# Issuing the store of the experts' last-slot rows from ScalarE's queue

**Trace summary.** The page is one execution under the profiler, slowest core; times in us unless marked ns, Lnnn a source line. Parts: engine busy times, 40 slices in busy tenths (PEclk is TensorE's granted clock), DMA queues, the critical chain, the costliest instruction groups (busy, mean ns, idle before and its releaser), DMA issues.

```text
span 1244.3 us, 20310 instructions
## 1 busy us (share of the span) xinstructions
PE 992.2 (80%) x7268; PEld 641.1 (52%) x7268; DVE 520.0 (42%) x1575; ACT 739.2 (59%) x982; POOL 409.6 (33%) x404
## 2 busy tenths in 40 slices
PE   5888787887888888877717999945787674999978
PEld 3543233332345455444316999932444443999966
DVE  7772711454212342430522333347876740333325
ACT  3588999999999999999102444414453300444420
POOL 0000000001230034055122556620288884566550
PEclk9999888988999999999667999966799876999987
DMA  9991000000110012000686999648132524999948
GB/s 352 394 392 69 1 1 1 18 1 17 49 55 29 1 49 74 10 14 3 196 221 172 289 290 288 144 135 267 62 125 108 174 56 116 267 296 283 264 56 329
DMA packets 94948, 176.21 MB, mean 142 GB/s; under 512 B 13134, under 2 KB 46895, under 8 KB 94848
## 3 DMA queue, kind: packets, MB, share of 16 engines
q1 hardware_dynamic: 57904, 130.02, 31.3%
q0 software_dynamic: 23616, 28.44, 10.8%
q10 hardware_dynamic: 13328, 16.45, 4.8%
HBM read 107.30 MB, written 83.72 MB: 154 GB/s over the span
## 4 chain that ended last, share of the span: by engine, by line
PE 28%; POOL 10%; DMA 4%; SPq 3%; issue 3%; DVE 2%; DVEq 1%; ACT 0%; POOLq 0%; ACTq 0%
PE PS L1465 14%; PE PS L1476 9%; POOL expert_in L335 7%; POOL pause L343 2%; PE PS L1452 2%; SPq L1261 2%; SPq L1262 1%; PE PS L1521 1%; PE PS L1505 1%; DMA expert_in<-lrow 1%; DMA spare_space<-expert_out 1%; DMA XE<-expert_in 1%; PE PS L1554 1%; DMA expert_out<-ob,yidx 1%; POOL expert_out L1351 0%
## 5 line engine op out<-in xcount | busy, mean ns | idle before, releaser
L335 POOL DMA_INDIRECT expert_in<-xp,didx x192 | 192.8, 1004 | 617.9 <-ACT PR L779 495.1
L774 ACT ACTIVATE PR<-PS 128x1024 f32<-128x1024 f32 (+3 forms) x312 | 277.1, 963 | 29.2 <-PE PS L643 13.7
L779 ACT ACTIVATE PR<-PR 128x2048 f32<-128x2048 f32 (+3 forms) x156 | 274.5, 1762 | 0.0
L1351 POOL DMA_INDIRECT expert_out<-ob,yidx x128 | 180.6, 1411 | 168.7 <-ACT ob L1663 125.8
L663 PE MATMUL PS<-PR,V 128*32 128x512 f32 (+3 forms) x768 | 96.0, 574 | 41.0 <-ACT PR L779 40.8
L1910 DVE SCALAR_TENSOR_TENSOR gta<-gth,PS 88x192 f32<-88x192 f32 x128 | 44.8, 350 | 193.1 <-ACT gth L1653 193.1
L643 PE MATMUL PS<-QT,KT 96*128 96x512 bf16 (+3 forms) x384 | 104.0, 364 | 12.2 <-ACT PR L774 9.4
L1653 ACT ACTIVATE gth<-PS 88x192 f32<-88x192 f32 x128 | 41.9, 327 | 107.1 <-PE PS L1465 107.1
L1663 ACT ACTIVATE ob<-PS,wslot 96x256 f32<-96x256 f32 x128 | 60.2, 470 | 61.8 <-PE PS L1476 59.5
L1465 PEld LDWEIGHTS PS<-XT,spare_space 128*88 128x88 f32 x960 | 92.0, 163 | 8.8 <-issue 2.6
L1465 PE MATMUL PS<-XT,spare_space 128*88 128x96 f32 x960 | 93.1, 253 | 2.1 <-ACT XT L1644 1.1
(11 more groups left out here) (271 smaller groups left out, 1535.0 us busy)
## 6 DMA issues: line engine op xcount, KB each, us to landing
spare_space<-in_wgu SPq DMA_DIRECT2D x60, 352.0 KB
expert_out<-zero SPq DMA_DIRECT2D x2, 8256.0 KB, 51.0
expert_in<-zero SPq DMA_DIRECT2D x2, 7776.0 KB, 39.6
XE<-expert_in ACTq DMA_DIRECT2D x32, 486.0 KB, 9.9
WGU<-in_wgu SPq DMA_DIRECT2D x44, 352.0 KB
spare_space<-expert_out SPq DMA_DIRECT2D x24, 512.0 KB, 6.2
spare_space<-in_wd SPq DMA_DIRECT2D x60, 176.0 KB
shared_space<-in_wgu SPq DMA_DIRECT2D x24, 352.0 KB
```

The lines of the kernel that those rows point to most:

```text
L335: pool.indirect_dma_start(out=buf_d[f], out_offset=bass.IndirectOffsetOnAxis(ap=didx[b][:, r, j:j + 1], axis=0), in_=xp[b][:, r, :], in_of ...
L774: act.activation(PR[:, n % 3, 2 * pr:2 * pr + 2, cols(v, s):CW], PS[:, S0 + 2 * pr:S0 + 2 * pr + 2, cols(v, s):CW], ACT.Tanh, scale=1.0 / ...
L779: act.activation(PR[:, n % 3, :, lo:CW], PR[:, n % 3, :, lo:CW], ACT.Exp, scale=SOFT_CAP).then_inc(exp_done, 1)
L1351: pool.indirect_dma_start(out=y_d[f], out_offset=bass.IndirectOffsetOnAxis(ap=yidx[:, n % 4, j:j + 1], axis=0), in_=ob[:, i % EU, :], in_o ...
```

**Starting point.**

- time, median of 3 runs (lowest to highest): 1242.32 us (1238.23 to 1243.95)
- the profiled execution: its time, its span: 1246.5 us, 1244.3 us
- granted TensorE clock, mean: 0.901 of full speed
- busy: PE, ACT, DVE, POOL: 80%, 59%, 42%, 33% of the span
- SyncE's queue: bytes, share of 16 DMA engines: 130.02 MB, 31.3%
- ScalarE's queue: bytes, share: 16.45 MB, 4.8%
- 600 to 620 us: PE busy, DMA: 15.12 us, 277 GB/s
- 620 to 640 us: PE busy, DMA: 6.99 us, 235 GB/s
- 640 to 660 us: PE busy, DMA: 0.00 us, 181 GB/s
- 660 to 680 us: PE busy, DMA: 18.43 us, 156 GB/s

**Computes.**

```python
x = x + attention(layernorm(x))
x = x + ffn(layernorm(x))          # routed stage 0
x = x + recurrence(layernorm(x))
x = x + ffn(layernorm(x))          # routed stage 1

def ffn(x):                        # E=64 experts, TOP_K=6, CAPACITY C=96, M=176
    topk_w, topk_i = route(x)
    flat = topk_i.reshape(-1)
    pos = ...                      # running count of the tokens of each expert
    slot = flat * C + jnp.minimum(pos, C - 1)
    buf = jnp.zeros((E * C, H)).at[slot].set(x[tok]).reshape(E, C, H)
    g, u = einsum(buf, Wg), einsum(buf, Wu)
    out = einsum(silu(g) * u, Wd).reshape(E * C, H)
    y = jnp.sum(out[slot].reshape(T, K, H) * topk_w[..., None], axis=1)
    return y + shared(x)
```

**Patch.** In both routed stages the wait for `lrow` and the store of it leave SyncE's program and stand in ScalarE's, ahead of its waits for the scatters. All else is as before.

```diff
-            def last_slots(f):
-                sp.wait_ge(last_rows, 16 * (f + 1))
-                sp.dma_start(buf_d[f].rearrange("(e s) c -> e s c", s=CAP)[:, CAP - 1, :], lrow[:]).then_inc(last_stored, 16)
-
...
             first_spare2(0)
-            last_slots(0)
             experts(0)
...
             first_spare2(1)
-            last_slots(1)
             experts(1)
...
+                act.wait_ge(last_rows, 16 * (f + 1))
+                act.dma_start(buf_d[f].rearrange("(e s) c -> e s c", s=CAP)[:, CAP - 1, :], lrow[:]).then_inc(last_stored, 16)
                 for b in range(NXP):
                     act.wait_ge(dispatched[b], 16 * CT * TOPK * chunks_in(b, NC * (f + 1)))
                 act.wait_ge(last_stored, 16 * (f + 1))
```

**After the run.** Change in run time: -0.54%.

The kernel with the change takes 1236.21 us (median of 5 runs, 1230.75 to 1239.21), the kernel before 1242.32 us (also 5 runs, 1238.23 to 1243.95). The ratio is 0.9946, 95% interval 0.9920 to 0.9972: 3.5 to 9.9 us are gained, 6.1 us by the medians.

The account below looks back on a forecast made before the run. The prediction took stage 0's start to be bound by the last-slot store, then the input load; TensorE starting at about 650 instead of 660.5 gains 10.5 us, stage 1 nothing: 1242.3 - 10.5, about 1232 us, range 1227 to 1238.

Parts of the forecast that it names:

- The store decides in stage 0, and nothing is at stake in stage 1: Start of each routed stage: the store ends stage 0's wait, the last scatter stage 1's (1045.2 us); nothing gained there.
- The store, issued at 632.8, lands at about 641; the scatter comes level and caps the gain: Stage 0: ScalarE issues 10 us earlier on an empty queue; 81 KB takes 7 to 9 us; last scatter lands by 640.5.
- The way to no gain that the prediction named: Stage 0: poor DMA share, store and input load 11 to 13 us each, start at 657, weights delayed; 1240 us.
- The input load grows from 4.1 to 8.5 us, as weights still stream: Stage 0: the 486 KB input load goes at 641 and takes 8.5 us under ending weight traffic, against 4.10 quiet.
- TensorE starts at about 650 instead of 660.5: 10.5 us gained: Start of stage 0's experts: TensorE, idle from 640 to 660, begins at about 650 instead of 660.5, gaining 10.5 us.
- The expert stage moves forward as a whole: Behind the start of stage 0: the expert stage is a chain of matmuls and moves forward as a whole.
- The sum: Whole kernel: 1242.3 - 10.5, about 1232 us.
- the stated range: Whole kernel: predicted 1232 us, range 1227 to 1238 us.
- A chance of 0.84 for more than 0.5%: Whole kernel: chance 0.84 of faster by over 0.5%, 0.13 within 0.5%, 0.03 slower.

**Why the prediction was right in its mechanism and too large in its size.**

The main cause of the outcome: in stage 0 the 81 KB store of the last-slot rows held up the loading of the first expert inputs. On SyncE it was issued at 642.8 us, behind the weight loads in its program, and then took 13.4 us behind them in its queue. From ScalarE it was issued at 633.0 and took 6.3 us (7.6 in a second trace), so that the last scatter, landing just after it, ends the wait. With the store moved in stage 0 alone the kernel took 1235.84 us, with it moved in stage 1 alone 1242.8 us, and without any store in stage 0 1235.73 us, against 1236.21 for the whole change and 1241 to 1242 us before. The gain is thus all in stage 0, and leaving the store out gains no more.

- **The store decides in stage 0, and nothing is at stake in stage 1.** Right. With the store moved in stage 1 alone the ratio was 1.0006 (0.9986 to 1.0026).
- **The store, issued at 632.8, lands at about 641; the scatter comes level and caps the gain.** Right, with the store a little faster than priced: issued at 633.02, it took 6.3 us and not 7 to 9 and landed at 639.3, the scatter at 639.8. The way to no gain that the prediction named, store and input load of 11 to 13 us each on a poorly served queue, did not come about: the store took 6.3 and 7.6 us in two traces, and the load alone came near, with 10.4 and 11.4 us. That a queue of its own was needed was shown by issuing the store just as early on SyncE's queue: it took 13.8 us, and the time did not move (1240.79 us, ratio 0.9991, 0.9968 to 1.0015). The Trainium skill, "DMA: Bandwidth & Descriptors", section "Queues, rings and completion order", has each DMA engine take turns between the queues that have work for it, and the trace agrees: 6.3 us on the nearly empty queue, 13.8 us behind the weights.
- **The input load grows from 4.1 to 8.5 us, as weights still stream.** Right in kind, too small: 10.4 us with the change, 11.4 with the store moved in stage 0 alone. The 8.5 were set below the 11.4 us of a 512 KB store under load because the traffic was to be ending; but the DMA engines still moved 242 GB/s from 640 to 650 us. With 2.6 MB of SyncE's loads held back until the first inputs had landed it took 7.2 us, and the kernel 1231.04 us, 4.8 us less than with the store moved in stage 0 alone. The Trainium skill, "DMA: Bandwidth & Descriptors", section "Issuing engines are not separate DMA queues", says that DMAs of different issuing engines run on the same 16 DMA engines and interleave. The trace agrees: the load on ScalarE's queue fell from 10.4 to 7.2 us when SyncE's loads were held.
- **TensorE starts at about 650 instead of 660.5: 10.5 us gained.** This is the step that failed, in its second number. 650 was hit (650.37), in part by luck: the inputs were asked for 1.2 us sooner than foretold, and their load took 1.9 us longer. But 660.5 was read from one execution of 1246.5 us, 4.2 us above the kernel's median. Two more traces with the store where it was began at 659.5 and 656.6 us, so the mean is 658.9, and 650.9 for the two traces with it moved: 8 us. Counted from SyncE's first DMA of this part it is 8 us too, 57.8 against 49.9, but the three older traces alone spread from 55.4 to 60.2. The sum then took the 10.5 off the median of 1242.3, to which that execution did not belong; off its own 1246.5 it gives 1236.0, and the profiled execution of the changed kernel took 1236.2.
- **The expert stage moves forward as a whole.** The traces agree: from the experts' first matmul in stage 0 to that in stage 1 are 389.4 us before (660.51 to 1049.96) and 389.6 after (650.37 to 1040.00), and the rest to the end 194.3 and 194.1 us. Nothing is given back later in this pair.

The measured 6.1 us lie between the 10.5 of the sum and the 4.3 at the slow end of the stated range (1238 us). A chance of 0.84 for more than 0.5% was too sure: the ratio 0.9946 is only just beyond 0.995, and its interval of 0.9920 to 0.9972 holds values on both sides. What stays open is the last 2 us, between the 8 us of five traces and the 5.1 and 6.1 us of two sets of medians (in the second of these, five runs each, the means are 7.1 us apart). All lie within 3.5 to 9.9 us, and single executions of the kernel before spread from 1234.5 to 1248.0 us, so this may be chance. That spread goes with the clock granted to TensorE: of 29 further executions of the kernel before, the four with a mean of 0.904 of full speed or less took 1245.4 to 1246.5 us, the seven with 0.914 or more had a median of 1236.7, and the profiled one, 1246.5 us, had 0.901. It is not shown that the clock is the cause, as idle time lowers its mean as well: between 640 and 660 us, with TensorE idle, 0.50 was granted, which is the lower of its two levels (1.2 GHz).

**What to carry to other kernels.**

A small transfer that a stage waits for belongs neither behind bulk loads in an engine's program nor behind them in its queue: here issuing it early in the loaded queue gave nothing. That the other queue alone, with a late issue, would have given something was not tried. Before counting such a gain, price the transfer that comes next: it moves forward into the same traffic, and 6 to 7 of about 15 us went that way (14.8 and 6.8 by the means of five traces). And when a gain is worked out from one trace, compare the time of that execution with the median first; where it is as far off as here (4.2 us beside a gain of 10.5), take a second trace.

**What was not expected of the hardware.**

- The same 81 KB store, issued at 633.0 in two kernels amid the same kind of traffic, took 6.3 us on a queue that carried nothing else just then and 13.8 us in the loaded one, where it landed 0.2 us behind the 512 KB load ahead of it. In stage 1, with little traffic, it took 2.0 us from either engine. That 512 KB load took 16.4 to 19.1 us in the run of weight loads and 3.6 us when it was held back and issued first after a pause.
- Issuing a load took SyncE 0.35 to 0.43 us at the start of its run of loads (600.7 to 603.2 us), and again after the pause of the held loads (0.35 to 0.40 us). In between, single issues took up to 3.49 us, the long ones 8 to 10 us apart: before, the last load ahead of the store was issued at 639.29 and held SyncE until 642.78. What it waits for then is not shown.
- How much the load of 486 KB suffers depends on when it falls: 4.0 to 4.2 us at 652 to 656 us, 7.15 with part of the weights held, 10.4 to 11.4 at 638 to 647 us.
